# A recurrence over tokens moved to 32x32 squares turned by VectorE, in two halves of 128 columns

### What does this kernel compute?

```python
# x: (16, 56, 56, 128), T = 56 * 56 = 3136 tokens of 128 channels
x = x + conv_attention(group_norm(x), ...)        # 7x7 shifted windows, 4 heads
t = x.reshape(16, 3136, 128)
t = t + linear_attention(layer_norm(t), W, b)     # q, k, v; causal sums over the tokens
Wx = batch_norm(layer_norm(t) @ ffn_W.T) * gamma + beta     # statistics over all tokens of all images
def step(y, wx_t):
    y = sigmoid(wx_t + y @ V.T)
    return y, y
_, ys = scan(step, zeros, Wx)                     # one step after another along the 3136 tokens
t = t + ys
```

### What was edited?

The layout of `t2` and of the output is now by channel quarter: row `32 q + r` of a tile holds, for the 32 channels of quarter q, the token of column `32 b + r`, square by square; each 32-channel run has its layer norm factor behind it (33 numbers). The linear attention writes its tokens in this form, in runs of 33 numbers, with one transfer for each part of a unit that lies within one segment. In the scan, VectorE's own 32x32 transpose turns two steps at once (128x512), tokens into `uT` and states into the output's tile or into PSUM; TensorE has no turns left. The products and the sigmoids are done for two halves of 128 columns each, with a bank pair and semaphores of their own. Of a tile's pairs of steps (tiles have up to 10 steps) three in five have their sum with the token made by GpSimd, in one operation for a tile; the others by VectorE. The output leaves in squares and is put in order on the host.

The core of the diff, first the linear attention's side:

```diff
-    t2 = nc.dram_tensor("t2", (B, T, C + 1), F32, kind="Internal").ap()
+    t2 = nc.dram_tensor("t2", (C, STEPS, NB, SF), F32, kind="Internal").ap()
...
-        tn = sb("tn", [P, XS, 2, E])
+        tn = sb("tn", [P, XS, 2, QUADS, SF])
...
+        def pieces(n):
+
+            found = []
+            for a in range(2):
+                first = (2 * n + a) * P
+                token = first
+                while token < first + P:
+                    upto = min(first + P, (token // STEPS + 1) * STEPS)
+                    found.append((a, token - first, upto - first, token // STEPS, token % STEPS))
+                    token = upto
+            return found
+
+        def stores_through(k, units):
+
+            return 16 * sum(len(pieces(m)) for m in range(k, units, XS))
+
...
-        EARLY = 3 * UNITS // 4
+        EARLY = -(-EARLY_BLOCKS * SQ * STEPS // (2 * P))
...
-                    sp.dma_start(rows(t2, n), tn[:, n % XS]).then_inc(stored[n % XS], 16)
+                    for a, p, q, col, s in pieces(n):
+                        dst = bass.AP(t2.tensor, ((col % SQ * STEPS + s) * NB + col // SQ) * SF,
+                                      [[NB * SF, q - p], [SQ * STEPS * NB * SF, QUADS], [1, SF]])
+                        sp.dma_start(dst, tn[p:q, n % XS, a]).then_inc(stored[n % XS], 16)
...
-                        last = nc.scalar.activation(u2[:, n % S, a, 0:C], tn[:, n % XS, a, 0:C], ACT.Copy, scale=rstd[:, row, 2 + a:3 + a])
+                        last = nc.scalar.activation(quads(u2[:, n % S, a, 0:C]), tn[:, n % XS, a, :, 0:SQ], ACT.Copy, scale=rstd[:, row, 2 + a:3 + a])
...
-                        nc.gpsimd.tensor_copy(tn[:, n % XS, :, C:E], rstd[:, (n + AHEAD) % S, 2:4].unsqueeze(2)).then_inc(tabled, 1)
+                        nc.gpsimd.tensor_copy(tn[:, n % XS, :, :, SQ], rstd[:, (n + AHEAD) % S, 2:4].unsqueeze(2).broadcast_to([P, 2, QUADS])).then_inc(tabled, 1)
...
-                            last = nc.vector.scalar_tensor_tensor(tn[:, n % XS, a, 0:C], held[:, a * E:a * E + C], rden[:, a, :],
-                                                                  xc[:, n % XS, a, :], ALU.mult, ALU.add)
+                            last = nc.vector.scalar_tensor_tensor(tn[:, n % XS, a, :, 0:SQ], quads(held[:, a * E:a * E + C]), rden[:, a, :],
+                                                                  quads(xc[:, n % XS, a, :]), ALU.mult, ALU.add)
```

and the scan's:

```diff
-MAIN_PLAN = [(0, 4, True), (4, 10, True)] + [(14 * j, 14, True) for j in range(1, 13)] + [(182, 8, True), (190, 4, True), (194, 2, True)]
+MAIN_PLAN = [(0, 4, True), (4, 8, True)] + [(12 + 10 * j, 10, True) for j in range(17)] + [(182, 8, True), (190, 4, True), (194, 2, True)]
...
-LONGEST = 14
+LONGEST = 10
+KEPT_TILES = 3
+U_PAIRS = 4
+Y_PAIRS = 3
+EARLY_BLOCKS = 7
...
+    b_state = [[bank[2 * h + i] for i in range(2)] for h in range(2)]
+    b_y = bank[4:6]
...
+    def by_pool(j):
+
+        return plan[j][1] // 2 * 3 // 5 if FIRST <= j < TILES - 2 else 0
...
+        def store(j):
+            s, size, _ = plan[j]
+            sp.wait_ge(summed, vector_sums(j + 1))
+            at_least(sp, pool_summed, pool_sums(j + 1))
+            sp.dma_start(out[:, s:s + size, :, :].rearrange("p s b r -> p s (b r)"), ob[:, slot(j), 0:size, :]).then_inc(stored[slot(j)], 16)
+        def load(j):
+            if j < FIRST:
+                return
+            s, size, _ = plan[j]
+            if j >= 4:
+                sp.wait_ge(u_made, j - 3)
+            sp.dma_start(tb[:, j % 4, 0:size, :, :], t2[:, s:s + size, :, :]).then_inc(loaded[j % 4], 16)
+        for j in range(TILES + 4):
+            if inside(j - 4, TILES) and j - 4 >= FIRST:
+                store(j - 4)
+            if inside(j, TILES):
+                load(j)
+        for k in range(KEPT_TILES):
+            sp.wait_ge(stored[k], 16 * len(range(FIRST + k, TILES, KEPT_TILES)))
     @block.gpsimd
     def _(pool):
+        def scale(j):
+            if not inside(j, TILES):
+                return
             pool.wait_ge(loaded[j % 4], loads(j))
-                pool.wait_ge(u_turned, after[j - 2])
+            if j >= 2:
+                pool.wait_ge(u_turned, pairs_to[j - 1])
+            blocks = slice(EARLY_BLOCKS, NB) if j < 2 and FIRST else slice(0, NB)
+            ffn.scale_tile(tiles, j, blocks, plan[j], j % 2).then_inc(u_made, 1)
+        def residual(j):
+            if not inside(j, TILES) or not by_pool(j):
+                return
+            pool.wait_ge(y_turned, pairs_to[j] + by_pool(j) - WARM_PAIRS)
+            size = 2 * by_pool(j)
+            kept = ob[:, slot(j), 0:size, :].rearrange("p s (b r) -> p s b r", b=NB)
+            nc.gpsimd.tensor_tensor(kept, kept, tb[:, j % 4, 0:size, :, 0:SQ], ALU.add).then_inc(pool_summed, 1)
+        for j in range(TILES + 2):
+            scale(j)
+            residual(j - 2)
     @block.tensor
     def _(pe):
-        def turn_tokens(t):
-                return
-                mm = nc.tensor.transpose(b_u[t % 2][:, g * SEGP:(g + 1) * SEGP], ub[:, j % 2, g, i, :], ident[:, :])
-            mm.then_inc(u_turned, 1)
+        def input_part(t, h):
             if not inside(t, NT):
                 return
             if t == 0:
                 pe.wait_ge(ffn.ready, 1)
-            nc.tensor.matmul(b_state[t % 2][:, 0:COLS], ffn.fT[:, :], uT[:, t % 2, :], start=True, stop=False).then_inc(w_done, 1)
+            pe.wait_ge(u_turned, t // 2 + 1)
+            at_least(pe, y_made[h], t - 1)
+            nc.tensor.matmul(b_state[h][t % 2][:, 0:HALF], ffn.fT[:, :], uT[:, t // 2 % U_PAIRS, t % 2, half(h)],
+                             start=True, stop=False).then_inc(w_done, 1)
+        def state_part(t, h):
             if not inside(t, NT):
                 return
+            at_least(pe, y_made[h], t)
             if t > 0 and t == WARMED:
                 pe.wait_ge(handed, 1)
-            nc.tensor.matmul(b_state[t % 2][:, 0:COLS], ffn.vT[:, :], before, start=False, stop=True).then_inc(v_done, 1)
-        def turn_states(t):
-                return
-                mm = nc.tensor.transpose(b_y[t % 2][:, g * C:(g + 1) * C], y[:, t % 2, g * SEGP:(g + 1) * SEGP], ident[:, :])
-            mm.then_inc(y_turned, 1)
-            turn_tokens(t + 2)
-            turn_states(t - 1)
+            before = start[:, half(h)] if t in (0, WARMED) else ffn.state(t - 1)[:, half(h)]
+            nc.tensor.matmul(b_state[h][t % 2][:, 0:HALF], ffn.vT[:, :], before, start=False, stop=True).then_inc(v_done[h], 1)
+        for t in range(-1, NT):
+            for h in range(2):
+                state_part(t, h)
+                input_part(t + 1, h)
     @block.vector
     def _(dve):
-        def turned_out(t):
+        def turn_tokens(p):
+            if not inside(p, PAIRS):
                 return
-            dve.wait_ge(u_turned, t + 1)
+            j, i = where[p]
+            dve.wait_ge(u_made, j + 1)
+            at_least(dve, w_done, 4 * (p - U_PAIRS + 1))
+            nc.vector.transpose(uT[:, p % U_PAIRS].rearrange("p s c -> p (s c)"),
+                                ub[:, j % 2, i:i + 2].rearrange("p s b r -> p (s b r)")).then_inc(u_turned, 1)
...
+        def turn_states(p):
+            if not inside(p, PAIRS) or p < WARM_PAIRS:
                 return
-            dve.wait_ge(y_turned, kept(t + 1))
-            nc.vector.tensor_tensor(ob[:, j % 2, :, i, :], b_y[t % 2][:, 0:COLS].rearrange("p (g c) -> p g c", g=NG),
-            turned_out(t + 2)
+            j, i = where[p]
+            for h in range(2):
+                dve.wait_ge(y_made[h], 2 * p + 2)
+            at_least(dve, stored[slot(j)], stores(j))
+            states = y[:, p % Y_PAIRS].rearrange("p s c -> p (s c)")
+            if i < 2 * by_pool(j):
+                nc.vector.transpose(ob[:, slot(j), i:i + 2, :].rearrange("p s c -> p (s c)"), states).then_inc(y_turned, 1)
+            else:
+                nc.vector.transpose(b_y[p % 2], states).then_inc(y_turned, 1)
+        def residual(p):
+            if not inside(p, PAIRS) or p < WARM_PAIRS:
+                return
+            j, i = where[p]
+            if i < 2 * by_pool(j):
+                return
+            dve.wait_ge(y_turned, p - WARM_PAIRS + 1)
+            nc.vector.tensor_tensor(ob[:, slot(j), i:i + 2, :].rearrange("p s (b r) -> p (s b) r", b=NB),
+                                    b_y[p % 2].rearrange("p (s r) -> p s r", r=SQ),
+                                    tb[:, j % 4, i:i + 2, :, 0:SQ].rearrange("p s b r -> p (s b) r"), ALU.add).then_inc(summed, 1)
+        for p in range(-3, PAIRS + 1):
+            hand(p)
+            turn_states(p - 1)
+            if p == PAIRS:
                 if FIRST:
+                    ffn.measure_gap(ffn.state(NT - 1)).then_inc(final_out, 1)
                 else:
+                    nc.vector.tensor_copy(final[:, :], ffn.state(NT - 1)).then_inc(final_out, 1)
+            turn_tokens(p + 3)
+            residual(p - 1)
...
+            for h in range(2):
```

(130 more changed lines are left out.)

50 lines of the change are left out of this document (6 added, 44 removed).

### Where does the old version spend its time?

How to read it: one execution, slowest core, us unless ns; L and a number is a source line. 1 busy time by engine, 2 the same in 40 slices (tenths; PEclk the granted TensorE clock), 3 DMA queues, 4 the chain that set the end, 5 groups by cost and what they waited for, 6 DMA issues and landing times.

```text
span 1848.6 us, 57765 instructions
## 1 busy us (share of the span) xinstructions
PE 1821.1 (99%) x19624; PEld 1615.1 (87%) x19624; DVE 1523.8 (82%) x4706; ACT 1214.1 (66%) x3179; POOL 1009.8 (55%) x1177
## 2 busy tenths in 40 slices
PE   7999999999999999899999999999999999999998
PEld 6888888888888888799999999999999998888886
DVE  7888888888888888788888888888888887566665
ACT  5777778877787877666666666666666665333333
POOL 6878888888888888633333333333333334432321
PEclk9999999999999999999999999999999999999999
DMA  5333333333333332122222222222223222656543
GB/s 169 102 104 107 107 107 105 105 103 103 105 107 107 107 85 80 47 70 74 66 69 68 67 68 67 70 65 70 64 70 91 70 68 74 222 183 218 190 166 127
DMA packets 207108, 187.02 MB, mean 101 GB/s; under 512 B 14576, under 2 KB 190944, under 8 KB 206816
## 3 DMA queue, kind: packets, MB, share of 16 engines
q1 hardware_dynamic: 205664, 182.14, 32.9%
q10 hardware_dynamic: 1152, 1.13, 0.2%
HBM read 105.95 MB, written 77.27 MB: 99 GB/s over the span
## 4 chain that ended last, share of the span: by engine, by line
PE 54%; issue 27%; POOL 16%; DVE 1%; DMA 1%; POOLq 0%; ACT 0%; ACTq 0%; DVEq 0%; SPq 0%
POOL la_rstd L999 11%; PE k_psum L346 7%; PE k_psum L296 6%; PE k_psum L289 6%; PE k_psum L314 6%; PE k_psum L330 5%; PE k_psum L362 5%; PE k_psum L1425 5%; PE k_psum L1416 5%; PE k_psum L280 4%; POOL la_spread L993 3%; PE k_psum L1406 2%; PE k_psum L1433 2%; POOL la_tn L1004 2%; POOLq L39 0%
## 5 line engine op out<-in xcount | busy, mean ns | idle before, releaser
L993 POOL TENSOR_SCALAR la_spread<-la_mv 128x4 f32<-128x4 f32 (+1 forms) x203 | 45.8, 226 | 477.9 <-DVE la_mv L1103 477.8
L615 POOL TENSOR_TENSOR wa_prob<-wa_prob,wa_peak 128x784 f32<-128x784 f32 x128 | 194.6, 1521 | 117.3 <-DVE wa_peak L481 117.3
L940 ACT ACTIVATE la_ve<-k_psum 128x256 f32<-128x256 f32 x196 | 75.4, 385 | 232.5 <-PE k_psum L821 232.5
L999 POOL TENSOR_TENSOR la_rstd<-la_spread,k_exponent 128x4 f32<-128x4 f32 (+1 forms) x203 | 207.5, 1022 | 17.2 <-POOL la_spread L993 0.4
L1490 ACT ACTIVATE sc_y<-k_psum,sc_cols 128x256 f32<-128x256 f32 x207 | 98.0, 473 | 177.0 <-PE k_psum L1425 177.0
L809 PE MATMUL k_psum<-la_uT,la_wt 128*128 128x256 f32 x784 | 201.9, 380 | 0.0
L622 POOL TENSOR_TENSOR wa_prob<-wa_prob,wa_inv 128x784 f32<-128x784 f32 x128 | 195.0, 1523 | 11.3 <-DVE wa_inv L442 11.3
L1059 DVE SCALAR_TENSOR_TENSOR la_fqk<-k_psum,la_raised 128x512 f32<-128x512 f32 x196 | 135.6, 692 | 74.8 <-ACT la_raised L932 74.6
L1214 POOL TENSOR_TENSOR sc_ub<-sc_tb 128x3584 f32<-128x3584 f32 (+6 forms) x22 | 92.8, 4222 | 172.6 <-PE k_psum L1406 171.3
L473 DVE TENSOR_TENSOR wa_prob<-k_psum,wa_bias 128x784 f32<-128x784 f32 x128 | 125.0, 976 | 66.2 <-PE k_psum L314 66.1
L932 ACT ACTIVATE la_raised<-k_psum,la_minus_one 128x512 f32<-128x512 f32 x196 | 134.7, 687 | 43.3 <-PE k_psum L809 43.1
(11 more groups left out here) (138 smaller groups left out, 5299.5 us busy)
## 6 DMA issues: line engine op xcount, KB each, us to landing
t<-la_tn SPq DMA_DIRECT2D x196, 129.0 KB, 2.2
la_xc<-x SPq DMA_DIRECT2D x196, 128.0 KB, 2.1
wa_xT<-in_x_cm SPq DMA_DIRECT2D x124, 196.0 KB, 3.3
sc_tb<-t SPq DMA_DIRECT2D x12, 1806.0 KB, 8.1
out<-sc_ob SPq DMA_DIRECT2D x12, 1792.0 KB, 12.1
wa_xw<-in_x_tok SPq DMA_DIRECT2D x64, 224.0 KB, 2.7
wa_xw<-in_x_tok SPq DMA_DIRECT2D x64, 168.0 KB, 2.3
x<-wa_y SPq DMA_DIRECT2D x64, 168.0 KB, 2.8
```

The costliest lines, as they stand in the source:

```text
L615: nc.gpsimd.tensor_tensor(s, s, peak[:, k % S, :].unsqueeze(2).broadcast_to([128, PAIRS * HEADS, WIN]), ALU.subtract).then_inc(lowered, 1)
L999: nc.gpsimd.tensor_tensor(rstd[:, n % S, used], spread[:, used], exponent[:, used], ALU.pow).then_inc(rooted, 1)
```

### How fast was the old version?

| | us |
|---|---|
| median of 3 runs | 1854.74 |
| lowest and highest | 1854.69, 1855.6 |
| span of the profiled execution | 1848.6 |
| TensorE busy in it | 1821.1 (99%) |
| VectorE busy | 1523.8 (82%) |
| ScalarE busy | 1214.1 (66%) |
| GpSimd busy | 1009.8 (55%) |

### What did the forecast say?

TensorE was taken to bound the scan: 208 steps, about 270 us, would take 196 at 0.94 us each, a gain of some 75. Predicted 1782 us, 8 times in 10 between 1762 and 1850; slower: 0.17.

### Faster or slower?

The kernel now needs 3.9% less time.

| | before | after |
|---|---|---|
| median, us | 1855.17 (4 runs, 1854.69 to 1855.97) | 1782.78 (4 runs, 1780.78 to 1784.76) |
| span of the profiled execution | 1848.6 | 1782.8 |
| TensorE busy in it | 1821.1 | 1749.7 |
| VectorE, ScalarE, GpSimd busy | 1523.8, 1214.1, 1009.8 | 1509.8, 1269.8, 1073.7 |

The ratio is 0.9613, with a 95% interval of 0.9599 to 0.9626: 72 us less. The forecast was 1782 us.

The account below looks back on a forecast made before the run.

Parts of the forecast that it names:

- TensorE bounds the scan before; without turns the chain of one half does.: Scan step: TensorE's products and turns make 1.32 us; without turns products need 0.88, and one half's chain may end it.
- The half's chain takes about 0.9 us, and the step, with some allowance, 0.94.: Scan: product, sigmoid, next product, 1.25 us for 256 columns, fall to 0.9 for half; step taken as 0.94 us.
- A turn of 512 columns costs VectorE 0.69 us.: Scan, VectorE: a turn of 512 columns is priced as the PSUM operation of that width, 0.69 us.
- VectorE needs 1.66 us of a pair of steps with GpSimd's help, and there is little room.: Scan, VectorE: two turns and 0.4 sums cost 1.66 us a pair against 1.8; slower turns would show at once.
- GpSimd: 4.4 us for a tile's scaling and 2.6 for its sums.: Scan, GpSimd: at 1.72 ns an element, a tile of 10 steps needs 7.0 of 9 us.
- The linear attention costs the same, the handover a microsecond at most.: Linear attention: its arithmetic costs the same; its handover of the last tokens changes by a microsecond at most.
- The way to a slower kernel, short stores.: Linear attention's stores: 1024 runs of 132 bytes; at twice 30 ns each, 60 to 90 us lost, kernel near 1870 us.

### Why the prediction came out right, and what of it did not hold

The forecast was 1782 us from 1855 and the kernel took 1782.78. The main cause: the scan's step fell from 1.30 us to 0.95 us, because two limits went at once. TensorE's step of 1.30 us was products (0.88) plus four turns (0.44); the chain of 256 columns, product, sigmoid, product, was 1.25 to 1.27 us. With the squares and VectorE's turns but a single chain of 256 columns the kernel took 1850.55 us, 4 us less than before; with two halves but the turns left on TensorE, 1855.03 us, no difference. Both together took 72 us off.

That the total came within 1 us is partly luck. The forecast had the scan gain some 75 us, and it gained 71.7. From median to median the spans shrank by 69 us; the other 3 us of the 72 lie between a run's time and its span, for which the forecast had no term and the traces show no cause.

- *TensorE bounds the scan before; without turns the chain of one half does.* Held. With a quarter of TensorE's columns in the scan left out, the step stayed at 0.94 to 0.95 us. The margin is small: TensorE's own four slots make 0.90 us.
- *The half's chain takes about 0.9 us, and the step, with some allowance, 0.94.* Step measured: 0.95. From the load of the half's weights to its sigmoid it took 0.53 us (I had 0.70 less 0.22, plus 0.04, 0.52), the sigmoid 0.37 (I had 0.47 less 0.13, 0.34) and the way to the next load 0.05. The term that was off is the sigmoid: half the columns saved 0.105 us (473 to 368 ns), not 0.13. The allowance of 0.04 stood for nothing named, and that it covered this is luck.
- *A turn of 512 columns costs VectorE 0.69 us.* Measured 0.67 to 0.73. By the Trainium skill, "Vector Engine (DVE) Microarchitecture Reference", section 3.8, the transposing array is pipelined to sustain one element per cycle and lane. The trace agrees, as a turn of 512 columns (0.67 to 0.73 us) costs what a plain operation of that width out of PSUM costs (0.69 us).
- *VectorE needs 1.66 us of a pair of steps with GpSimd's help, and there is little room.* This step missed: the sum of durations isn't what the engine needs. With all sums moved to VectorE, 2.05 us of durations a pair, the kernel took 1784.92 us, the same within the interval. A turn of states, a turn of tokens and a sum started 0.61, 0.59 and 0.58 us apart where VectorE was behind, 1.78 in all, of the 1.89 us that the chain gives a pair. By the same intervals two turns and 0.4 sums need 1.43 us. The sharing with GpSimd, a part of the change, is worth nothing here that can be measured.
- *GpSimd: 4.4 us for a tile's scaling and 2.6 for its sums.* The scaling took 4.46 us, the sums 3.17 for 1536 elements, 2.06 ns each and not 1.72: that price was taken from another operation, the scaling. Off the path, so without effect.
- *The linear attention costs the same, the handover a microsecond at most.* The handover is 0.9 us longer. The stage took 782.8 us before and 783.3 to 789.2 in the four kernels that store in short runs once (783.7 in the changed one); with rows of 528 bytes it was back at 782.9. So the short runs cost 0.5 to 6 us, differently in each execution, and the traces show where: VectorE waited 1.4 to 1.5 us in all for the stage's loads in the three kernels with long runs, and 5.3, 11.9, 16.2 and 30.7 us in the four with short ones, the last being the one of 789.2 us. The kernel with rows took 1779.22 us, 3.6 less than the changed one; the two ratios' intervals overlap.
- *The way to a slower kernel, short stores.* A run of 132 bytes took less engine time than supposed: the share rose from 0.23 to 0.40, not to 0.6; (0.40 - 0.23 x 256/512) x 16 x 3.98 us / 1024 is an estimate of 18 ns, where a run of half a kilobyte took about 29. So the stage hid all but the few us above. But the danger was sized far too small. I gave a unit of 4.3 to 4.5 us for twice the engine time; with every store made twice a unit took 6.6 us and the kernel 2321.82 us. The step that failed adds engine time linearly: at 18 ns, 2048 runs and the loads' 7.3 us would be 44 of the 64 us available and still hide. Per run it was then (0.74 x 16 x 6.6 - 7.3) / 2048, about 35 ns, each store held the sync engine's queue for 0.92 us instead of 0.46, and that queue, which also issues the loads, waited for work only 5 of 500 us. Which of the two was the first limit is open. The Trainium skill, "DMA: Bandwidth & Descriptors", Specifications, gives 512 bytes as the least size of a transfer for full rate, with a read-modify-write below it. The trace agrees in part: at 0.40 of the engines the short runs cost 18 ns for a quarter of the bytes of a 29 ns run. What the engines do within such a run, no run here shows.

### What carries over to other kernels?

Where an engine's load and a dependent chain lie close together, here 1.30 and 1.26 us, removing one brings only the gap; cost both before choosing, and change both or neither. Read what an engine needs from start to start where it is behind and never waits; the sum of durations overstates it, and an engine that is shown as busy throughout may still be waiting. Before a layout is paid for by short DMA runs, look at two reserves, the engines' share and how long the issuing queue still waits for work: here they were 0.40 and 243.5 of 500 us, and with every store made twice 0.74 and 5 of 500.

### What did the runs show of the hardware that I had not expected?

- VectorE operations of 512 columns overlap by 0.07 to 0.10 us when nothing holds them apart: durations 0.71, 0.67, 0.65, starts 0.61, 0.59, 0.58 us apart. The overlap can hide a wait: with a turn held back until the sigmoid was done, the sum ahead of it and the turn started 0.66 us apart, and the profile showed no idle time.
- VectorE's 32x32 transpose writes PSUM as readily as SBUF: 727 ns against 673 to 711 ns for 128x512.
- Short DMA runs (132 bytes) are nearly free up to a point and then not: 1024 in a unit of 3.98 us cost the stage 0.5 to 6 us, twice as many cost the kernel 539 us, with the engines at a share of 0.74, a load landing after 6.7 us instead of 3.0 (2.1 with long runs only), and a granted clock of TensorE of 0.89 in that stretch, where it was busy 435 of 600 us.
- TensorE can be shown as 100% busy at 848 instructions in 100 us and at 636: a waiting product and the gap behind it are counted as busy.
